# Four-layer graph network on one core: 64-wide segment sums stream their columns twice, and ScalarE's table is loaded ahead of the first layer's loop

## The diff under test

`sums` gets, for the passes with W = 64, a moving operand in which the 64 columns of the ring slot stand twice (a broadcast axis of length 2), and an output that covers the columns of its own tile and those of the next tile in the same PSUM bank. The last tile of each half block stays 64 wide. The next tile's first matmul starts its columns afresh, so the second copy is overwritten. The callers hand `out(j, n)`, n tiles wide. Nothing changes for Sage0 (65 columns) and Sage1 (128). In Sage0 ScalarE gets one activation of one column ahead of its loop. No loop, wait or signal is altered.

```diff
+        def both(ap):
+            return ap.rearrange("p (o w) -> p o w", o=1).to_broadcast([P, 2, W])
...
         for j in tiles:
             for k in range(2):
-                last = pe.matmul(out(j), hot_matrices(at, j // GT)[:, k, j % GT, :],
-                                 ring[:, bass.ds(places[k][j - first] * W, W)], start=(k == 0), stop=(k == 1))
+                rows = ring[:, bass.ds(places[k][j - first] * W, W)]
+                wide = W == D and j % GT < GT - 1
+                last = pe.matmul(out(j, 2) if wide else out(j, 1), hot_matrices(at, j // GT)[:, k, j % GT, :],
+                                 both(rows) if wide else rows, start=(k == 0), stop=(k == 1))
...
-            sums(pe, m, range(q * GT, q * GT + GT), lambda j: ps[q][:, (j % GT) * D:(j % GT + 1) * D],
+            sums(pe, m, range(q * GT, q * GT + GT), lambda j, n: ps[q][:, (j % GT) * D:(j % GT + n) * D],
                  D, self.hot_at(u)).then_inc(S(f"agg{q}"), 1)
...
+        def scalar_loop(self, act, windows):
+
+            nc.scalar.activation(stat[:, 1, 4, 0:1], eps_c[:, :], ACT.Relu)
+            super().scalar_loop(act, windows)
```

More of the change, by code:

```diff
@@ L1243, in collect_chunk @@
             W = self.pitch
-            sums(pe, m, range(c * CT, c * CT + CT), lambda j: ps[c][:, (j % CT) * W:(j % CT + 1) * W],
+            sums(pe, m, range(c * CT, c * CT + CT), lambda j, n: ps[c][:, (j % CT) * W:(j % CT + n) * W],
                  W, self.hot_at(u)).then_inc(S(f"agg{c}"), 1)
```

## The program it belongs to

```python
x = _layernorm(x + sage3(x, src, dst))       # three layers: relu(h @ ws + mean_agg(h) @ wn + b), 64->128->128->64
x = _layernorm(x + gcn2(x, edge_index))      # two normalised convolutions: segment_sum(norm * (x @ W)[s], d) + b
x = _layernorm(x + gin(x, edge_index))       # h = x + segment_sum(x[src], dst); x + relu(mlp(h))
x = _layernorm(x + mpnn(x, src, dst, edge))  # messages = mlp([x[src], x[dst], edge]); mlp([x, segment_sum(messages)])
```

## Where the time went without the edit

| | us |
|---|---|
| median of 3 runs | 6260.33 |
| lowest, highest run | 6242.03, 6272.64 |
| profiled execution, span from first to last instruction | 6282.3 |
| TensorE matmul busy | 5525.7 (88%) |
| VectorE busy | 4169.7 (66%) |
| POOL busy | 3865.2 (62%) |
| ScalarE busy | 2249.6 (36%) |

### Its profile

One profiled execution on the slowest core, in us unless ns is written; L12 is line 12 of the kernel. 1 busy time (PEld: TensorE's weight loads), 2 busy tenths in 40 slices (PEclk: granted clock), 3 DMA queues, 4 the chain that ended last, 5 costly groups with the idle time before them and its releaser, 6 DMA issues. The chain is left out here.

```text
span 6282.3 us, 130219 instructions
## 1 busy us (share of the span) xinstructions
PE 5525.7 (88%) x39618; PEld 4963.8 (79%) x39619; DVE 4169.7 (66%) x6902; ACT 2249.6 (36%) x6826; POOL 3865.2 (62%) x3226
## 2 busy tenths in 40 slices
PE   3888898969998888978999899969999689999998
PEld 3777777759998788878999899967777567777776
DVE  4444444447776789885666788858888746665655
ACT  0333333322222333330001588843333234444443
POOL 3442442337885666637777677856666377777773
PEclk9999999989999778778888899978888899999998
DMA  1333333335555455543334344432222222222222
GB/s 34 127 121 118 129 112 126 112 123 201 200 201 177 136 161 157 158 142 92 101 101 107 119 141 141 147 80 80 83 85 84 63 58 75 71 71 71 70 72 53
DMA packets 259156, 706.87 MB, mean 113 GB/s; under 512 B 86436, under 2 KB 87620, under 8 KB 236646
## 3 DMA queue, kind: packets, MB, share of 16 engines
q1 hardware_dynamic: 156198, 586.53, 26.5%
q0 software_dynamic: 102848, 119.09, 10.0%
HBM read 389.05 MB, written 314.60 MB: 112 GB/s over the span
## 5 line engine op out<-in xcount | busy, mean ns | idle before, releaser
L664 PE MATMUL ps_all<-arena 128*128 x22400 | 2944.7, 295 | 438.6 <-issue 357.4
L664 PEld LDWEIGHTS ps_all<-arena 128*128 128x128 f32 x22400 | 2871.2, 211 | 548.9 <-issue 543.9
L649 DVE TENSOR_TENSOR arena<-iota,window 128x2048 f32<-128x2048 f32 x708 | 1599.0, 2283 | 30.3 <-issue 24.9
L628 POOL DMA_INDIRECT arena<-n_t,ix_now x800 | 980.4, 1225 | 566.7 <-issue 283.5
L628 POOL DMA_INDIRECT arena<-y_t,ix_now x800 | 996.1, 1245 | 353.9 <-issue 248.3
L628 POOL DMA_INDIRECT arena<-x_rows,ix_now x400 | 453.3, 1133 | 674.1 <-DMA ix_now<-src_ix 413.1
L628 POOL DMA_INDIRECT arena<-x_t,ix_now x400 | 493.5, 1234 | 326.3 <-DMA ix_now<-src_ix 177.1
L1665 POOL DMA_INDIRECT store_a<-x_t,ix_now x400 | 476.5, 1191 | 201.0 <-issue 124.7
L1227 PEld LDWEIGHTS ps_all<-w,tp 128*128 128x128 f32 x4000 | 492.7, 196 | 86.4 <-issue 85.6
L1301 DVE TENSOR_TENSOR store_a<-ps_all,b1r 128x512 f32<-128x512 f32 x200 | 138.3, 692 | 626.3 <-PE ps_all L1227 626.3
L1665 POOL DMA_INDIRECT store_a<-x_t,ix_dst x400 | 450.4, 1126 | 136.8 <-issue 136.5
(11 more groups left out here) (185 smaller groups left out, 7778.5 us busy)
## 6 DMA issues: line engine op xcount, KB each, us to landing
x_t<-store_a SPq DMA_DIRECT2D x150, 512.0 KB, 3.1
load_b<-x_t SPq DMA_DIRECT2D x150, 512.0 KB, 3.3
s_t<-store_a SPq DMA_DIRECT2D x50, 1024.0 KB
n_t<-store_b SPq DMA_DIRECT2D x50, 1024.0 KB
load_a<-s_t SPq DMA_DIRECT2D x50, 1024.0 KB
y_t<-store_b SPq DMA_DIRECT2D x100, 512.0 KB
load_a<-x_cols SPq DMA_DIRECT2D x50, 512.0 KB
s_t<-store_a SPq DMA_DIRECT2D x50, 512.0 KB
```

The lines of the kernel that those rows point to most:

```text
L628: pool.indirect_dma_start(out=slot_rows(at, W, pitch), out_offset=None, in_=table, in_offset=bass.IndirectOffsetOnAxis(ap=ix_now[:, at:at ...
L649: V.tensor_tensor(hot_matrices(at, q), iota[:, :].unsqueeze(1).unsqueeze(1).to_broadcast([P, 2, GT, P]), window[:, :, bass.ds(m * NT + q * ...
L664: last = pe.matmul(out(j), hot_matrices(at, j // GT)[:, k, j % GT, :], ring[:, bass.ds(places[k][j - first] * W, W)], start=(k == 0), stop ...
```

## On the chip

Faster: a run takes 3.1% less time than it did.

The changed kernel takes 6060.21 us (median of 4 runs, 6053.79 to 6063.97) against 6263.97 us for the kernel before in 4 runs. The ratio is 0.9689, with a 95% interval of 0.9663 to 0.9716: 3.1% faster. The forecast was 6032 us, -3.6%. The medians are 204 us apart, against the 228 us of the sum. The profiled execution's span went from 6282.3 to 6062.2 us, 220 us less; the profiled execution of before was a long one (18 us above its median), that of the changed kernel is 2 us above.

A forecast was written before the change was run, and what follows sets the result against it. TensorE, 88% busy and partly at a low clock, bounds the kernel, with VectorE or POOL close behind. Terms -75 - 98 - 9 - 4 - 42 = -228 us from 6260 give 6032 us, range 5960 to 6130.

The forecast's parts named there:

- The clock: In the five 64-wide passes: 64-wide sums keep TensorE's clock low after a fall; 128-wide sums bring it back.
- The copies cost nothing: In TensorE's sums: the weight load, 112 ns a record, hides the second 64 columns; without that cover, 54 ns a record.
- Sage2, -75: Sage2: shrinks to VectorE's limit of 13.3 us a block, with 13 us left for falls; -75 us, bounds -40 and -88.
- Gcn1 and Gcn2, -9: Gcn1 and Gcn2: POOL's gathers set the pace, only the tail behind the last gather goes; -9 us, bounds 0 and -25.
- Update, -4: Update: clock already 0.99 and POOL near its limit, only the cold first block gains; -4 us, bounds 0 and -10.
- The table, -42: Sage0: 23 activation table loads leave the path, 30 us, plus 12 us of low clock; -42 us, bounds -30 and -75.
- Rival 1: Whole kernel: only TensorE's gaps decide the clock, so width changes nothing and ScalarE's part stays; 6224 us, chance 0.08.
- Gin, -98: Gin: 49 blocks at 13.9 us against 785 us, less 6 us for cold start; -98 us, bounds -60 and -129.
- with 13.9 us a block: Gin: the block time assumed after the change, giving 681 us over 49 blocks; VectorE's busy time is 13.4 us a block.
- Rival 3: Sage2 and Gin: the clock still falls often at gaps, eating half of their gain; 6119 us, chance 0.10.

The follow-up runs named there:

- the width alone: The changed kernel without the activation ahead of Sage0's loop, so the table is loaded inside the loop again: 6107.10 us, ratio 0.9774.
- the table's part alone: The kernel before with only the activation ahead of Sage0's loop added, which moves the table load there: 6223.62 us, ratio 0.9951.
- the run with four gathers: The changed kernel with Gcn1 gathering 4 of 8 edge tiles a block, so it does not compute the network: 5931.47 us, ratio 0.9480.
- the run with the early slot numbers: The changed kernel with Sage0's sums wide too, and TensorE reading slot numbers of the next sums earlier in Sage0 and Gin: 5942.37 us.

## Afterwards

### Why the prediction was right, and where it was off

**The clock.** Shown by three runs: the width alone takes most of the low time out of Sage2 and Gcn1 and all of it out of Gin while the gaps stay, 130 columns do the same for Sage0, and half of the copies give clocks between in Sage2 and Gcn1. Whether the chip counts columns, or the time that they stream, was not separated: in these kernels one follows from the other.

**The copies cost nothing.** Right. With a third copy the further 64 columns cost 51 ns, close to the 54 ns that the prediction read from the earlier trace rows; that it came close is luck, since the two lengths there, 221 and 275 ns, are of records of one and the same width. That the spacing grows with the columns, as the Trainium skill has it ("TensorE: Matmul & The Clock Gate", section "Back-to-back issue gap"), shows in this kernel only from the third copy on.

**Sage2, -75.** Measured -74. VectorE was the limit that stayed: it is busy 652.06 of 666 us.

**Gcn1 and Gcn2, -9.** Measured -10, as +2 and -12, both within the scatter of these passes (with the table's part alone, at the old clock, they took 622 and 629 us). Against those two figures the width gained nothing in either pass. That POOL holds Gcn1 is shown by the run with four gathers; for Gcn2 it is argued from POOL's rate.

**Update, -4.** Measured -11. TensorE's busy time fell by 8 us there (1129.76 to 1121.36), so most of it may be low time that went; no run tests it.

**The table, -42.** Measured -43 in the whole, -40 alone. The drain that the Trainium skill adds to a load ("ScalarE: Activation LUTs", section "What ACT_TABLE_LOAD costs") would have made it 61 us for the loads alone, more than the pass gained in either kernel. The page gives that drain for a switch to a different set, and here one load ahead of the loop serves all of it, so the 23 were no such switches. (Rival 1 of the prediction prices this part at 36 us where the term has 42; by the term it would be 6218 us and not 6224.)

**Gin, -98.** This is the term that was mis-sized: -78. The step was "with 13.9 us a block", a mean of two blocks at the full clock, 13.5 and 14.2. The first of them followed a low stretch, and a block after a slow one is no measure of the steady pace. The steady block is 14.2 to 14.4 us. What it has above VectorE's 13.4 us, the only floor that the prediction named, is the handing to and fro between VectorE and TensorE: with TensorE's gap for slot numbers moved, a block without a fall is 13.75 us, and with half a microsecond less on VectorE as well 13.6. This one term is 20 us, more than the whole difference between sum and span (8 us); Update and Gcn2 came out 7 and 8 us better than forecast, Gcn1 7 us worse.

**The total.** The sum was set against the median of before, and the medians differ by 204 us, 24 less than forecast. The windows of before stand in the long profiled execution, which flatters the table: Gcn1 and Gcn2 took 8 and 11 us more in it than in the kernel with the table's part alone, which leaves them as they were.

**Rival 3** (falls at gaps take back half) did not decide, but it is there: Sage2 has 0.95 and not 1.00, and in the run with the early slot numbers it took nearly all of Gin's gain.

### What to carry to other kernels

Read the granted clock by stage and ask what TensorE streams there. In this kernel the float32 records of 64 and 65 columns keep their pace at 128 and at 130 columns, so a second copy of the columns was free and kept the clock at or near 2.4 GHz; at 192 columns it cost more than it gave. Then ask who stands behind TensorE in that stage, for the gain ends at that engine (74 us in Sage2, nothing in Gcn1, from the same edit). When a pass gets shorter and its clock changes too, compare blocks without a fall before naming the limit: 28 us in Gin looked like VectorE's, and some 20 of them were the clock's. Take a steady block from a run of equal blocks, and not from the one that follows a slow one.

### What the runs showed that was not expected

- Half of the copies bring nearly everything: the clock of Sage2 is 0.92 instead of 0.95, and the whole kernel is 15 us slower, which is not clear of noise.
- Reading the slot numbers of 4 tiles into TensorE's registers stood for 1.3 us of idle time ahead of Sage0's first sums, and moving it was worth 79 us in Sage0, as much as the width gave in Gin.
- Moving one gap in Gin brought falls of the clock back (0.96 instead of 1.00), though TensorE idles no longer in a block without a fall (1.73 us against 1.76). Its two gaps stand side by side now, but the same pair and a longer one (1.21 and 1.03 us) also stand in blocks at 1.00; what decides it stays open.
